# First attention: scores computed a second time turned, maxima as rows of the contraction, strips of 32 rows

## The diff under test

The parts are now two fp32r parts and three products (24 rows), so four heads lie in strips of 32 partitions each. The scores of a head are computed once with the queries as rows (`a_rows`), from which VectorE takes only the maxima, two heads at a time. The maxima, in two parts, are turned and written by DMA as two further rows of the stacked q, against rows of ones in the stacked k. A second product with the keys as rows (`a_columns`, 26 rows) then gives turned scores less the maximum; one exponential over two heads writes the turned probabilities straight to SBUF. The stages of the pipeline are laid out anew, the rows of batch b+1 beside the columns of batch b; loops are unrolled; the normalisation of x and the residual go to GpSimd, the normalisation of y and the copy of the values to ScalarE. The stack has four buffers in place of two.

```diff
-PART_PAIRS = ((0, 0), (1, 1), (0, 1), (1, 0), (0, 2), (2, 0))
+PART_PAIRS = ((0, 0), (0, 1), (1, 0))
...
+        NBUF = 4
+        STRIPS = 4
+        STRIP = P // STRIPS
+        SROWS = len(PART_PAIRS) * D1
+        MROWS = SROWS + 2
...
+        stk = over("stk", work_at, [P, NBUF, 2, H1 // 4, S], F32R)
...
-            def stack(n, j, first):
+            def stack(n):
+                if n >= 2:
+                    sp.wait_ge(a_stk[(n - 2) % NBUF], STACKED * ((n - 2) // NBUF + 1))
                 sp.wait_ge(a_parts, n + 1)
-                sp.dma_start(qk_dram[j].rearrange("r p s -> p r s"), parts[:, :, :]).then_inc(a_scr, 16)
-                if first:
-                    sp.wait_ge(s_zero, j + 1)
-                sp.wait_ge(a_scr, n * 16 + 16)
-                both = stk[:, j * STK:(j + 1) * STK].rearrange("p (a h s) -> p a h s", a=2, h=H1)
-                for r, pair in enumerate(PART_PAIRS):
-                    for a in range(2):
-                        src = qk_dram[j, pair[a], :, a * S:(a + 1) * S].rearrange("(h d) s -> d h s", d=D1)
-                        sp.dma_start(both[r * D1:(r + 1) * D1, a, :, :], src).then_inc(a_stk, 16)
+                for a in range(2):
+                    for r, pair in enumerate(PART_PAIRS):
+                        sp.dma_start(qk_dram[n % 2, a, r].rearrange("q g s -> g q s"), parts[:, pair[a], a * S:(a + 1) * S]
+                                     .bitcast(F32)).then_inc(a_scr, 16)
+                if n < NBUF:
+                    sp.wait_ge(s_zero, n + 1)
+                else:
+                    sp.wait_ge(a_st, (n - NBUF + 1) * NP)
+                sp.wait_ge(a_scr, SCRATCHED * (n + 1))
+                for a in range(2):
+                    for j in range(STRIPS):
+                        src = qk_dram[n % 2, a, :, j * D1:(j + 1) * D1].rearrange("r d g s -> r d (g s)")
+                        sp.dma_start(stk[j * STRIP:j * STRIP + SROWS, n % NBUF, a, :, :].bitcast(F32), src).then_inc(a_stk[n % NBUF], 16)
+            def max_rows(n, half):
+                sp.wait_ge(a_nmT, 2 * n + half + 1)
+                for part in range(2):
+                    dst = stk[SROWS + part:P:STRIP, n % NBUF, 0, half * 2:half * 2 + 2, :].bitcast(F32)
+                    src = nmT[part * 4 * GH:(part + 1) * 4 * GH, half, :]
+                    sp.dma_start(dst, src).then_inc(a_mr[half], 16)
...
+            stack(0)
+            for b in range(-1, NB):
+                if b >= 0:
+                    max_rows(b, 1)
+                if b + 2 < NB:
+                    stack(b + 2)
+                if b + 1 < NB:
+                    max_rows(b + 1, 0)
...
+            def a_max_parts(n, half):
+                pool.wait_ge(a_max, n * NP + 4 * half + 4)
+                if n >= 1:
+                    pool.wait_ge(a_nm_ps, 2 * n - 1 + half)
+                m = 4 * GH
+                nc.gpsimd.tensor_tensor(nmp[:, half, 0:m], nm[:, half, :], one[:, :].broadcast_to([P, m]), ALU.mult).then_inc(a_nmh, 1)
+                pool.wait_ge(a_nmh, 2 * n + half + 1)
+                nc.gpsimd.tensor_tensor(nmp[:, half, m:2 * m], nm[:, half, :], nmp[:, half, 0:m], ALU.subtract).then_inc(a_nmp, 1)
...
-        SB, TB = bank[0:3], bank[3:5]
-        QK, VX, OB = bank[5], bank[6], bank[7]
+        SR, ST2 = twin[0], twin[1:3]
+        MB, OB = bank[6], bank[7]
...
+            def head(buf, a, g, j, rows, at, size):
+                return stk[j * STRIP:j * STRIP + rows, buf, a, g, at:at + size]
...
+            def a_rows(n, k):
                 if k == 0:
-                    pe.wait_ge(a_stk, b * STACKED + STACKED)
-                if k == 0 and not first:
-                    pe.wait_ge(a_exp, b * H1 - 3)
-                elif k == 1 and not first or k == H1 - 1:
-                    pe.wait_ge(a_exp, b * H1 + (k - 1))
-                elif k >= 3:
-                    pe.wait_ge(a_exp, b * H1 + (k - 2))
+                    pe.wait_ge(a_stk[n % NBUF], STACKED * (n // NBUF + 1))
+                if n * NP + k >= 1:
+                    pe.wait_ge(a_max, n * NP + k)
                 for i in range(ST):
-                    q_at = (b % 2) * STK + (k * S + i * P)
-                    k_at = (b % 2) * STK + (H1 + k) * S
-                    last = nc.tensor.matmul(SB[score_bank(k)][:, i * S:(i + 1) * S], stk[0:KROWS, ds(q_at, P)],
-                                            stk[0:KROWS, ds(k_at, S)], start=True, stop=True)
+                    for t in range(2):
+                        j = 2 * (k % 2) + t
+                        last = nc.tensor.matmul(SR[:, t * 512 + i * S:t * 512 + (i + 1) * S],
+                                                head(n % NBUF, 0, k // 2, j, SROWS, i * P, P),
+                                                head(n % NBUF, 1, k // 2, j, SROWS, 0, S), start=True, stop=True)
                 last.then_inc(a_s, 1)
 
-            def a_turn_probs(b, h, first):
-                pe.wait_ge(a_exp, b * H1 + (h + 1))
-                if h >= 2 or not first:
-                    pe.wait_ge((a_pT, a_pTs)[h % 2], b * (H1 // 2) + h // 2)
-                for j in range(ST):
-                    for i in range(ST):
-                        last = nc.tensor.transpose(TB[h % 2][:, j * S + i * P:j * S + (i + 1) * P],
-                                                   prob[:, h % 4, i, j * P:(j + 1) * P], ident[:, :])
-                last.then_inc(a_t, 1)
-            def a_values(b, g, first):
+            def a_columns(n, k):
+                if k % 4 == 0:
+                    pe.wait_ge(a_mr[k // 4], 32 * (n + 1))
+                if n * NP + k >= 2:
+                    pe.wait_ge(a_exp, n * NP + k - 1)
+                for i in range(ST):
+                    for t in range(2):
+                        j = 2 * (k % 2) + t
+                        last = nc.tensor.matmul(ST2[k % 2][:, t * 512 + i * S:t * 512 + (i + 1) * S],
+                                                head(n % NBUF, 1, k // 2, j, MROWS, i * P, P),
+                                                head(n % NBUF, 0, k // 2, j, MROWS, 0, S), start=True, stop=True)
+                last.then_inc(a_st, 1)
+            def a_turn_max(n, half):
+                pe.wait_ge(a_nmp, 2 * n + half + 1)
+                if n + half >= 1:
+                    pe.wait_ge(a_nmT, 2 * n + half)
+                nc.tensor.transpose(OB[0:8 * GH, 0:P], nmp[:, half, :].bitcast(F32), ident[:, :]).then_inc(a_nm_ps, 1)
...
-            def a_turn_probs(b, h, first):
-                pe.wait_ge(a_exp, b * H1 + (h + 1))
-                if h >= 2 or not first:
-                    pe.wait_ge((a_pT, a_pTs)[h % 2], b * (H1 // 2) + h // 2)
-                for j in range(ST):
-                    for i in range(ST):
-                        last = nc.tensor.transpose(TB[h % 2][:, j * S + i * P:j * S + (i + 1) * P],
-                                                   prob[:, h % 4, i, j * P:(j + 1) * P], ident[:, :])
-                last.then_inc(a_t, 1)
...
+            for b in range(-1, NB):
+                for k in range(NP):
+                    if b >= 0:
+                        a_columns(b, k)
+                    if b + 1 < NB:
+                        a_rows(b + 1, k)
+                    if k == 0:
+                        if b >= 1:
+                            a_turn_outputs(b - 1, 2)
+                        if b >= 0:
+                            a_turn_max(b, 1)
+                        if b + 2 < NB:
+                            a_project_qk(b + 2)
+                    if k == 1 and b >= 1:
+                        a_values(b - 1, 3)
+                    if k == 2:
+                        if b >= 1:
+                            a_turn_outputs(b - 1, 3)
+                        if b + 1 < NB:
+                            a_project_v(b + 1)
+                    if k == 3 and b >= 1:
+                        a_turn_onat(b - 1)
+                    if k == 4:
+                        if b >= 0:
+                            a_turn_outputs(b, 0)
+                        if b + 1 < NB:
+                            a_turn_max(b + 1, 0)
+                        if b >= 1:
+                            a_project_out(b - 1)
+                    if k == 6 and b >= 0:
+                        a_turn_outputs(b, 1)
+                    if k == 7 and b + 3 < NB:
+                        a_turn_x(b + 3)
+                    if k >= 3 and k % 2 == 1 and b >= 0:
+                        a_values(b, (k - 3) // 2)
...
+            def a_exp_of(n, k):
+                act.wait_ge(a_st, n * NP + k + 1)
+                if k % 2 == 0 and n * NG + k // 2 >= 2:
+                    act.wait_ge(a_pv, n * NG + k // 2 - 1)
+                slot = 2 * k % (2 * GH)
+                nc.scalar.activation(probT[:, slot:slot + 2, :, :].rearrange("p h j s -> p (h j s)"), ST2[k % 2][:, :], ACT.Exp
+                                     ).then_inc(a_exp, 1)
...
-            def a_turned(b, h):
-                act.wait_ge(a_t, b * H1 + (h + 1))
```

(229 more changed lines are left out.)

268 lines of the change are left out of this document (70 added, 198 removed).

## What the kernel has to compute

```python
qkv = jnp.einsum('bse,ef->bsf', x, w_qkv)          # x is layer-normed before
q, k, v = ...                                      # 16 heads of 8
scores = jnp.einsum('bhsd,bhtd->bhst', q, k) * (1 / sqrt(8))
attn = jax.nn.softmax(scores, axis=-1)
out = jnp.einsum('bhst,bhtd->bhsd', attn, v)
out = out.transpose(0, 2, 1, 3).reshape(b, s, e) @ w_out
x = x + layernorm(out)
```

## The kernel as it stood

| what | value |
|---|---|
| time, median of 3 runs | 1508.18 us (1504.93 to 1510.55) |
| the profiled execution's own time | 1515.89 us |
| its span | 1514.1 us |
| busy over the span: PE, DVE, ACT, POOL | 1395.4, 1135.0, 1171.8, 419.1 us |
| from 140 to 180 us: PE, DVE, ACT, POOL | 35.8, 35.4, 34.2, 4.4 us |
| from 140 to 180 us: share of DMA, rate | 0.40, 53 GB/s |
| granted PE clock from 100 to 220 us | 1.00 |
| ACT copy of turned probabilities, 128x512 (L849) | 587 ns, 56 from 140 to 300 us |
| an issue of a stack DMA on SP (L256) | 0.33 us |
| fp32r matmul 128*128 by 128x512 (L772, experts) | 403 ns |

### One profiled run, no edit

The page is one execution under the profiler, slowest core; times in us unless marked ns, Lnnn a source line. Parts: engine busy times, 40 slices in busy tenths (PEclk is TensorE's granted clock), DMA queues, the critical chain, the costliest instruction groups (busy, mean ns, idle before and its releaser), DMA issues.

```text
span 1514.1 us, 31474 instructions
## 1 busy us (share of the span) xinstructions
PE 1395.4 (92%) x9254; PEld 997.5 (66%) x9254; DVE 1135.0 (75%) x4287; ACT 1171.8 (77%) x3138; POOL 419.1 (28%) x446
## 2 busy tenths in 40 slices
PE   1898988988899999999999999999979999999994
PEld 1666665666566666666666666666668777777783
DVE  2799888888677776777777777767635888888886
ACT  1788887888698888888888888888747777777772
POOL 3010010110033333333333333333313332333323
PEclk9999999999899999999999999999979999999997
DMA  5434434446000000000000000000013112112210
GB/s 94 60 50 48 57 53 46 57 53 96 21 8 8 6 1 7 7 7 7 7 7 7 0 7 7 7 7 0 1 34 81 43 50 55 53 43 52 56 29 14
DMA packets 57837, 47.24 MB, mean 31 GB/s; under 512 B 3580, under 2 KB 48182, under 8 KB 57782
## 3 DMA queue, kind: packets, MB, share of 16 engines
q1 hardware_dynamic: 57782, 46.58, 17.5%
HBM read 38.04 MB, written 8.52 MB: 31 GB/s over the span
## 4 chain that ended last, share of the span: by engine, by line
PE 66%; issue 15%; DMA 6%; DVE 5%; POOL 3%; ACT 2%; SPq 2%; POOLq 0%; DVEq 0%; ACTq 0%
PE bank L772 10%; PE bank L783 9%; PE bank L648 7%; PE bank L678 7%; PE bank L668 7%; PE bank L638 5%; DMA work<-qk_parts 5%; PE bank L691 4%; PE bank L629 4%; PE bank L659 4%; PE bank L630 4%; PE bank L657 4%; SPq L256 2%; POOL shared L335 1%; DVE hid_lo L1290 1%
## 5 line engine op out<-in xcount | busy, mean ns | idle before, releaser
L358 POOL TENSOR_TENSOR shared<-shared,rblk 128x384 f32<-128x384 f32 x256 | 212.2, 829 | 489.6 <-DVE rblk L1201 489.6
L870 ACT ACTIVATE shared<-bank,nmax 128x256 f32<-128x256 f32 x512 | 217.0, 488 | 39.0 <-DVE nmax L1104 38.1
L1004 ACT ACTIVATE bank<-bank,vcols 128x512 f32<-128x512 f32 x256 | 171.5, 670 | 83.3 <-PE bank L772 81.7
L1104 DVE TENSOR_REDUCE nmax<-bank 128x2 f32<-128x512 f32 x256 | 174.7, 683 | 53.9 <-PE bank L511 53.7
L1290 DVE TENSOR_TENSOR hid_lo<-bank,hid_hi 128x512 fp32r<-128x512 f32 x256 | 166.3, 686 | 64.3 <-ACT hid_hi L1011 59.3
L521 PE MATMUL bank<-ident,shared 128*128 128x128 f32 x1024 | 161.2, 281 | 9.3 <-ACT hTres L849 8.8
L1206 DVE COPY shared<-bank 128x384 f32<-128x384 f32 x256 | 142.1, 555 | 35.2 <-PE bank L668 35.1
L1011 ACT CAST hid_hi<-bank 128x512 fp32r<-128x512 f32 x256 | 147.6, 614 | 0.0
L380 POOL TENSOR_TENSOR acc<-acc,rr 128x512 f32<-128x512 f32 x56 | 72.9, 1302 | 263.5 <-DVE rr L1307 263.5
L511 PE MATMUL bank<-work 96*128 (+1 forms) x512 | 102.1, 281 | 39.4 <-DMA work<-qk_parts 27.1
L668 PE MATMUL bank<-ident,shared 128*128 128x128 f32 x768 | 133.4, 283 | 3.2 <-POOL shared L358 1.8
(11 more groups left out here) (155 smaller groups left out, 3221.0 us busy)
## 6 DMA issues: line engine op xcount, KB each, us to landing
work<-gates_t SPq DMA_DIRECT2D x64, 256.0 KB, 3.3
work<-qk_parts SPq DMA_DIRECT2D x192, 64.0 KB
qk_parts<-shared SPq DMA_DIRECT2D x16, 384.0 KB, 2.5
fin<-in_L_ffn_w SPq DMA_DIRECT2D x16, 256.0 KB, 2.8
xres<-in_L_attn_x SPq DMA_DIRECT2D x4, 512.0 KB, 6.5
out<-fin SPq DMA_DIRECT2D x8, 256.0 KB, 2.5
wqkvo<-in_L_ffn_Wq SPq DMA_DIRECT2D x1, 512.0 KB, 8.7
wqkvo<-in_L_ffn_Wk SPq DMA_DIRECT2D x1, 512.0 KB, 9.9
```

What stands on the lines that cost most here:

```text
L358: nc.gpsimd.tensor_tensor(pr, pr, rblk[:, p % 2, t, :].unsqueeze(2).broadcast_to([P, 3, P]), ALU.mult).then_inc(b_pn, 1)
L870: last = nc.scalar.activation(prob[:, k % 4, i, :], SB[score_bank(k)][:, i * S:(i + 1) * S], ACT.Exp, bias=nmax[:, k % 4, i:i + 1], scale=1.0)
L1004: nc.scalar.activation(HB[c][:, :], HB[c][:, :], ACT.Gelu_apprx_tanh, bias=vcols[:, b1_at:b1_at + 1], scale=1.0).then_inc(c_gelu, 1)
L1104: nc.vector.tensor_reduce(nmax[:, k % 4, :], SB[score_bank(k)][:, :].rearrange("p (i t) -> p i t", i=ST), X_AXIS, ALU.max, negate=True).th ...
```

## Measured

Slower: a run takes 9.9% more time than it did.

The changed kernel takes 1658.88 us (median of 4 runs, 1655.52 to 1661.0) against 1509.29 us before (4 runs, 1504.93 to 1510.55): a ratio of 1.0995 with a 95% interval of 1.0965 to 1.1025. It is 10% slower. The forecast was 1455 us, between 1412 and 1495.

A forecast was written before the change was run, and what follows sets the result against it. It took a loop of eight slots of about 2.1 us, through the single row-score buffer, to bind; with 1.5 us for DMA, 18.8 us a batch. Sixteen batches save 65 us, a deeper pipeline returns about 12: 1455 us, between 1412 and 1495.

The forecast's parts named there:

- the wrong sign: Whole kernel: predicted faster, 1455 us; chance of faster by over 0.5% 0.87, of slower by over 0.5% 0.09.
- The step that failed: First attention, DMA of stack and maxima: maxima queue behind the next batch's stack; 1.5 us a batch added for this.
- The queue's order: First attention: maxima travel by DMA behind the next batch's stack in one queue; counted within the added 1.5 us.
- The engines' totals: First attention, per batch: TensorE needs some 16.5 us, VectorE falls to some 14.5, ScalarE to some 13.5.
- the terms that the forecast names: TensorE per batch: 64 turns removed, 9.9 us; 32 score matmuls added, all 64 about 6.5 against 6.2 for the present 32.
- the forecast 18.8: First attention: time of one batch in us, with the loop of eight slots binding and 1.5 us added for DMA.
- The overlap of strips: First attention, score matmuls on TensorE: two in strips of 32 rows should overlap, so all 64 cost about 6.5 us.
- The strongest rival named ahead: First attention: strips don't overlap (TensorE 22.5 us) and maxima arrive late; batch 23.5 us, kernel 1530 us; no separate chance given.

## Looking back

### Why the prediction was wrong

**The main cause.** The kernel is 10% slower (1658.9 against 1509.3 us) because the new stack goes through DRAM on few of the 16 DMA engines (busy shares of 0.28 in the stores and 0.19 in the loads, for slowest dimensions of 4 and 3), on a path with too little lead. It took 24.6 us from the parts being ready to the maxima landing behind their stack, in a loop that closes once a batch, so that a batch took 31 us where it had taken 22.9. With the layout in DRAM and the order of a strip's rows alone altered, so that the slowest dimensions are 128 and 24, the same kernel took 1508.2 us: the whole loss. With the loads' side alone altered it took 1551.3 us. The issues of these DMAs became 3.6 us a batch shorter by the same edit; how much of the gain is theirs stays open. The forecast of 1455 us had the wrong sign.

**The step that failed.** The forecast said that the maxima travel behind the stack in one queue and that store and loads had taken 2.5 and up to 12.8 us, "though their pieces become 4 KB", and added 1.5 us a batch for it. It took the old durations and let the larger pieces shorten them. In place of 1.5 us, this term measured some 13 us: batches took 31.0 us in the mean, against 17.7 us in the shortest ones of a run that sent no more stacks after the fourth, where the forecast without the term has 17.3. Two readings were missed, both open in the diff. One is the access patterns, whose outermost dimensions had been 128 for the store and 8 for the loads and became 4 and 3. The other is the lead: the parts of batch b+2 are ready after the second of a round's eight slots and their stack is read in the first slot of the next round. At the forecast's pace six slots lie between, some 14 us (6/8 of 18.8), and the old durations alone, 2.5 and 12.8 us, already fill it before any issue is counted. The queue's order, which the forecast did name, was worth only 11 us when the maxima alone were issued ahead of the loads (1647.8 us).

**The engines' totals held.** Maxima were forecast at 1.2 us and took 1.224; exponentials at 1.0 and took 1.023; VectorE at 14.5 and ScalarE at 13.5 us a batch, and were busy for 13.3 and 12.5. TensorE was forecast at 16.5 us and was busy for 16.2 in a batch without a stack sent, at a clock of 0.90, but this figure doesn't follow from the terms that the forecast names: the 20.5 us that TensorE had been busy a batch, less 9.9 for the turns of probabilities and plus 0.3 for the scores, is 10.9. The groups of matmuls overlapped in time (each by itself adds up to 25.6 us a batch), so taking one away need not free its own busy time. With the DMA path repaired, batches at the mostly high clock took 18.5 us, against the forecast 18.8.

**The second error: the clock.** The forecast priced TensorE's work, without saying so, at 2.4 GHz, as the kernel before had it (1.00 in most windows). In the new stage it was granted 1.2 GHz for much of the time, and then TensorE's own work takes 25 us a batch. Under the slow DMA path this cost at most 0.8 us a batch (31.4 us at 0.50, 30.6 at 0.72). With the path repaired it hid the gain: 1508 us, level with before. One float32 matmul of 0.43 us over 128 rows, its result unused, added to each slot of the repaired kernel, raised the mean clock in windows of 40 us after 100 us from between 0.50 and 0.67 to between 0.91 and 0.96, brought all batches after 96 us to 20.5 or 20.6 us, and the kernel to 1473.2 us. An estimate of what the clock cost the repaired kernel: had its last 13 batches all taken 18.5 in place of 22.3 us in the mean, it would have been some 50 us faster, about 1459 us. No run shows this. What set the new stage apart from the old one is argued and not shown: the old one had 64 turns a batch over 128 rows and was granted 1.00, the new one's score products use 24 or 26 rows. TensorE was granted 0.50 over a batch in which it was recorded busy for 24.62 of 25.20 us. The Trainium skill, "TensorE: Matmul & The Clock Gate", section "Part 1: The HAM clock gate", says that "the default state is throttled, and activity releases the throttle"; the run with added matmuls agrees with that, while the batch at 0.50 shows that a TensorE recorded as almost always busy was not released from it. What in the added matmuls did it no run here tells apart: they had more rows, another type and simply more time than the score products, at the same number of columns.

**The overlap of strips held.** The forecast had score products in different strips of 32 rows overlap in time. With the added matmuls, at the mostly high clock, the products with the keys as rows were 329 ns each but 316 of them kept TensorE busy for only 39.9 us, 0.126 us apiece, and 316 of those with the queries as rows for 32.6 us, or 0.103; 64 of them, 32 of each, come to 7.3 us, against 6.5 forecast. The strongest rival named ahead, at 23.5 us a batch and 1530 us, joined strips that don't overlap with maxima that arrive late. The first half was not what happened. The second was, and was far more costly than the rival had it.

### What to carry to other kernels

When a change alters how data passes through DRAM, read the outermost dimension on both sides of each DMA as well as bytes and piece size, and hold the share of DMA engines in the profile against it: this stage waited for DMA at shares of 0.28 and 0.19, and the same bytes moved at a share of 0.58 once the layout was altered. Count the lead of a DMA round trip in slots before giving it a price; a transit longer than its lead sets the period, whatever the engines save. When a change replaces matmuls over 128 rows by ones over a few, price TensorE at both clocks. And where the profile prints a clock, hold the length of a matmul that recurs against it.

### What the runs showed of the hardware beyond what I expected

- A load of 96 KB took SP 0.67 us to issue as 24 rows of 4 KB on a slowest dimension of 3, and 0.38 us as 96 pieces of 1 KB on a slowest dimension of 24. More pieces, spread wider, were cheaper to issue as well as to move (165 in place of 76 GB/s in windows over the loads).
- The maxima, two DMAs of 8 KB, took 6.5 to 7.3 us to land behind the stack's loads on few engines, and 2.3 to 2.8 us behind the same bytes spread.
- Adding 0.43 us of TensorE work to each of 128 slots made a kernel 2.3% faster (1508.2 to 1473.2 us), through the granted clock.
